# A graph-attention kernel on eight cores: six row tiles clamped on their way out of the turning banks, and new orders on four engines

**Profiler page.** One profiled execution on the slowest core, in us unless ns is written; L12 is line 12 of the kernel. 1 busy time (PEld: TensorE's weight loads), 2 busy tenths in 40 slices (PEclk: granted clock), 3 DMA queues, 4 the chain that ended last, 5 costly groups with the idle time before them and its releaser, 6 DMA issues.

```text
span 58.8 us, 1047 instructions; the slowest of 8 cores (57.1 to 58.9 us)
## 1 busy us (share of the span) xinstructions
PE 51.8 (88%) x300; PEld 44.7 (76%) x300; DVE 45.2 (77%) x138; ACT 41.0 (70%) x81; POOL 36.8 (63%) x75
## 2 busy tenths in 40 slices
PE   2999999999996999999997999999999679999100
PEld 2999959878784877766885998998889479997000
DVE  4627026999998997499959999949899999977500
ACT  1700448679796698994599999999929999953000
POOL 4101622355888899799999956999876018881300
PEclk9999999999999999999999999999999999999995
DMA  0697799789999999989999999960000000000081
GB/s 0 197 234 125 240 333 323 268 283 376 323 327 323 358 364 323 295 307 354 354 323 334 368 351 290 340 279 28 0 0 0 0 0 0 0 0 11 20 336 29
DMA packets 3548, 12.37 MB, mean 210 GB/s; under 512 B 338, under 2 KB 338, under 8 KB 2770
## 3 DMA queue, kind: packets, MB, share of 16 engines
q1 hardware_dynamic: 3536, 12.26, 64.0%
q10 hardware_dynamic: 2, 0.00, 0.0%
HBM read 11.73 MB, written 0.52 MB: 208 GB/s over the span
## 4 chain that ended last, share of the span: by engine, by line
DMA 44%; SPq 24%; PE 11%; issue 7%; DVE 6%; DVEq 0%
DMA adj_sb<-adj 44%; SPq L352 9%; PE turn_bank L1223 8%; SPq L347 6%; SPq L342 4%; DVE adj_sb L811 2%; PE score_bank L1263 2%; DVE low_parts L927 2%; SPq L366 2%; SPq L360 2%; DVE out_sb L902 1%; SPq L356 1%; PE query_bank L1254 1%; PE small_bank L1254 1%; DVE off_bound L817 0%
## 5 line engine op out<-in xcount | busy, mean ns | idle before, releaser
L811 DVE TENSOR_SCALAR_CACHE_REDUCE adj_sb<-adj_sb 128x1024 f32<-128x1024 f32 (+1 forms) x8 | 13.9, 1749 | 2.0 <-DMA adj_sb<-adj 2.0
L630 ACT ACTIVATE adj_sb<-adj_sb,off_bound 128x1024 f32<-128x1024 f32 (+1 forms) x8 | 12.5, 1573 | 1.1 <-DVE off_bound L817 1.1
L407 POOL TENSOR_TENSOR rstd<-var_eps,half 128x2 f32<-128x2 f32 (+1 forms) x6 | 5.2, 867 | 7.6 <-DVE minus_mean L780 7.4
L764 DVE BATCH_NORM_STATS2 moments<-xk 128x6 f32<-128x256 f32 x16 | 5.7, 413 | 4.3 <-DMA xk<-x_keys 4.3
L1223 PE MATMUL turn_bank<-high_parts,h_hi 128*128 128x256 f32 x20 | 6.0, 301 | 1.0 <-DVE low_parts L927 1.0
L430 POOL TENSOR_TENSOR h_lo<-xk,h_hi 128x512 fp32r<-128x512 f32 x5 | 6.3, 1305 | 0.0
L799 DVE CUSTOM_DVE_ANT_0 adj_sb<-score_bank,adj_sb 128x512 f32<-128x512 f32 x8 | 5.5, 685 | 0.8 <-PE score_bank L1164 0.6
L1223 PE MATMUL turn_bank<-low_parts,h_hi 128*128 128x256 f32 x20 | 5.6, 282 | 0.0
L1223 PE MATMUL turn_bank<-high_parts,h_lo 128*128 128x256 f32 x20 | 5.6, 282 | 0.0
L1094 PE MATMUL query_bank<-warm 128*128 128x128 f32 x20 | 4.6, 429 | 1.0 <-DVE warm L745 1.0
L622 ACT ACTIVATE adj_sb<-adj_sb,bound 128x512 f32<-128x512 f32 (+1 forms) x6 | 5.1, 861 | 0.3
(11 more groups left out here) (140 smaller groups left out, 135.9 us busy)
## 6 DMA issues: line engine op xcount, KB each, us to landing
adj_sb<-adj SPq DMA_DIRECT2D x6, 1024.0 KB, 21.4
adj_sb<-adj SPq DMA_DIRECT2D x4, 512.0 KB, 11.9
xk<-x_keys SPq DMA_DIRECT2D x3, 512.0 KB, 8.8
prep_sb<-prep SPq DMA_DIRECT2D x2, 288.0 KB, 4.9
xk<-x_keys SPq DMA_DIRECT2D x2, 256.0 KB, 4.7
out<-out_sb SPq DMA_DIRECT2D x2, 256.0 KB, 2.7
wv_sb<-wv_bv SPq DMA_DIRECT2D x1, 384.0 KB, 17.9
xo<-x_small SPq DMA_DIRECT2D x1, 256.0 KB, 10.4
```

What stands on the lines that cost most here:

```text
L407: pool.tensor_tensor(rstd[:, s], var_eps[:, s], half[:, 0:1].broadcast_to([P, len(t)]), ALU.pow).then_inc(root_step[g], 1)
L630: act.activation(s, s, ACT.Exp, bias=off_bound[:, t:t + 1], scale=-OFF_SCALE, accum_out=sums[:, t, n:n + 1]).then_inc(off_summed[t], 1)
L764: last = dve.bn_stats(moments[:, i, :], x_tile(i))
L811: dve.tensor_scalar(a, a, 1.0, None, ALU.mult, ALU.min, accum_out=off_min[:, i, k:k + 1]).then_inc(off_done[i], 1)
```

**Old kernel.**

| | before |
|---|---|
| time, median of 3 runs | 60.99 us (60.78 to 62.24) |
| profiled execution's own time | 61.15 us |
| its span on the page's core | 58.8 us (cores: 57.1 to 58.9) |
| PE busy | 51.8 us (88%) |
| DVE busy | 45.2 us (77%) |
| ACT busy | 41.0 us (70%) |
| POOL busy | 36.8 us (63%) |
| granted TensorE clock, mean of each core | 0.988 to 1.000 |
| DMA | 12.37 MB, mean 210 GB/s |

**Task.**

```python
h = jnp.maximum(_layernorm(x, axis=-1), 0.0)          # x: 4096 x 256
# _L0_gnn_ref(h, b=adj, edge_encoding=adj, ...), rows of h beyond 2048 too
query, key, value = h @ Wq.T + bq, h @ Wk.T + bk, h @ Wv.T + bv
a = jnp.where(mask, query @ key.T * scale, 0.0)       # mask: same graph
scores = (a + b + edge_encoding) * jnp.where(mask, 1.0, -1000000.0)
out = x + (jax.nn.softmax(scores, axis=-1) * mask) @ value
```

**Patch.** Groups 2, 3 and 4 each have two tiles whose rows were normalised and clamped at zero by DVE (group 2) or POOL (groups 3 and 4) before TensorE turned them. Now TensorE turns these six tiles unclamped: the copies out of the turning banks clamp (ACT with Relu, DVE with a maximum inside its subtraction), and POOL clamps the rows in SBUF later. POOL also takes the small moment steps of groups 1 and 2 and the rounding of one pair of rows, DVE copies the first turned group, the first of the two big off-graph rows is loaded in two halves, and the lists of all four engines are put in another order.

```diff
     NORM_ON_POOL = (0, 0, 0, 2, 2, 0)
+    LATE_RELU = (2, 3, 4)
+    OFF_LOADS = (2, 1)
+    RELU_ORDER = (3, 4, 2)
-    MOMENTS_ON_POOL = (3, 4, 5)
+    MOMENTS_ON_POOL = (1, 2, 3, 4, 5)
...
             for t in range(BT):
-                load_rows(t, t, slice(OFF, N)).then_inc(off_in[t], 16)
+                for i, s in enumerate(HALVES if OFF_LOADS[t] > 1 else (slice(OFF, N),)):
+                    load_rows(t, t, s).then_inc(off_in[t][i], 16)
...
+                def round_rows(p):                       # POOL
...
+                    pool.tensor_copy(h_hi[:, split_slice(p), :], h_pair(p)).then_inc(h_hi_ready[p], 1)
...
-                    pool.wait_ge(pool_norm, sum(NORM_ON_POOL[:g + 1]))
-                    s = slice(GROUPS[g][-n], GROUPS[g][-1] + 1)
+                    if g not in LATE_RELU:
+                        pool.wait_ge(pool_norm, sum(NORM_ON_POOL[:g + 1]))
+                        clamp(g)
+                def clamp(g):
+                    s = slice(GROUPS[g][-2], GROUPS[g][-1] + 1)
+                    if g in LATE_RELU:
+                        pool.wait_ge(turned[g], 1)
                     pool.tensor_scalar(xk[:, s, :], xk[:, s, :], BIG, 0.0, ALU.min, ALU.max
                                        ).then_inc(pool_h_ready, 1)
...
                 normalise(4)                             # POOL's list
+                root(5)
                 split_turned(3)
-                root(5)
+                clamp(3)
+                clamp(4)
                 split_turned(4)
+                round_rows(6)
+                clamp(2)
+                split_rows(1)
+                split_rows(7)
                 split_rows(6)
+                mask_small(0)
                 split_rows(4)
+                mask_small(1)
                 split_rows(5)
-                split_rows(7)
-                split_rows(1)
-                mask_small(0)
-                mask_small(1)
                 shift_rows()
...
-                        last = act.copy(hT_hi[:, i, turned_cols(g)],
-                                        turn_bank[g % 2][i][:, 0:len(t) * P])
+                        last = act.activation(hT_hi[:, i, turned_cols(g)],
+                                              turn_bank[g % 2][i][:, 0:len(t) * P],
+                                              ACT.Relu if g in LATE_RELU else ACT.Copy)
...
                 normalise(0)                             # ACT's list
                 take_G()
-                keep_turned(0)
                 take_bias()
                 normalise(1)
                 act.wait_ge(w_ready, 1)
                 take_query(0, Q_32, q_32_ready)
                 keep_turned(1)
+                round_query()
                 normalise(2, slice(0, 2))
                 round_rows(1)
-                round_query()
+                take_spread()
+                round_turned(2)
                 normalise(3)
-                round_turned(2)
-                take_spread()
...
                 keep_turned(5)
-                exp_big(1, 0)
-                exp_big(1, 1)
+                exp_off(0, 1)
                 exp_big(0, 0)
                 exp_big(0, 1)
+                exp_big(1, 0)
                 take_query(1, Q_small, q_small_ready)
+                exp_big(1, 1)
                 take_probs(1)
                 exp_big(0, 2)
                 exp_big(1, 2)
+                take_probs(2)
+                exp_small(0)
+                take_probs(4)
                 exp_off(1, 0)
+                exp_off(0, 0)
+                take_probs(5)
                 exp_off(1, 1)
-                take_probs(5)
+                take_probs(6)
                 exp_small(1)
-                exp_small(0)
-                take_probs(6)
-                exp_off(0, 1)
-                exp_off(0, 0)
-                take_probs(4)
+                exp_off(2, 1)
+                exp_off(2, 0)
+                exp_off(3, 1)
+                factors(0)
                 take_small_probs()
-                exp_off(2, 0)
-                exp_off(2, 1)
-                factors(0)
                 exp_off(3, 0)
-                exp_off(3, 1)
                 factors(1)
...
+                    if g in LATE_RELU:                   # DVE, split_turned
+                        dve.scalar_tensor_tensor(out=hT_lo[:, i, s], in0=full, scalar=0.0, in1=high,
+                                                 op0=ALU.max, op1=ALU.subtract).then_inc(hT_ready[g], 1)
...
+                    if g in LATE_RELU:                   # DVE, normalise: no clamp
+                        return
...
+                keep_turned(0)                           # DVE's list
                 stats_of(2)
                 variance_of(2)
                 stats_of(3)
                 variance_of(3)
                 normalise(2, slice(2, 4))
                 stats_of(4)
-                score(0, 1)
+                split_query()
                 variance_of(4)
-                split_query()
+                score(0, 0)
                 split_turned(2, 0)
                 split_turned(2, 1)
-                score(0, 0)
...
                 weigh(1)
                 take_rows(0)
-                take_rows(1)
                 sum_in(1)
                 divide(1)
+                take_rows(1)
                 finish_small(OT - 2)
...
-                    if NORM_ON_POOL[g]:                  # TensorE, turn
-                        pe.wait_ge(pool_h_ready, sum(n > 0 for n in NORM_ON_POOL[:g + 1]))
+                    if NORM_ON_POOL[g] and g in LATE_RELU:
+                        pe.wait_ge(pool_norm, sum(NORM_ON_POOL[:g + 1]))
...
                 spread_weights()                         # TensorE's list
+                scores_plain(0)
+                turn(2)
                 scores_plain(1)
-                turn(2)
-                scores_plain(0)
+                scores_high(1, 0)
                 turn(3)
+                scores_low(1, 0)
+                turn(4)
                 scores_high(1, 1)
                 scores_low(1, 1)
-                scores_high(1, 0)
-                scores_low(1, 0)
-                turn(4)
+                scores_high(2, 0)
+                scores_low(2, 0)
                 scores_high(2, 1)
                 scores_low(2, 1)
-                scores_high(2, 0)
-                scores_low(2, 0)
-                scores_high(3, 1)
-                scores_low(3, 1)
                 turn(5)
                 scores_high(3, 0)
                 scores_low(3, 0)
+                scores_high(3, 1)
+                scores_low(3, 1)
                 queries(1)
                 turn_probs(0)
                 turn_probs(1)
+                scores_small()
                 turn_probs(2)
                 turn_probs(3)
-                scores_small()
                 attend(0)
...
                 values_small()
+                attend(2)
                 turn_small()
-                attend(2)
                 attend(3)
```

More of the change, by code:

```diff
@@ L210, in build_program @@
         adj_in = [sem(f"adj_in{c}") for c in range(NC)]
-        off_in = [sem(f"off_in{t}") for t in range(BT)]
+        off_in = [[sem(f"off_in{t}{i}") for i in range(OFF_LOADS[t])] for t in range(BT)]
         small_in = [[sem(f"small_in{t}{i}") for i in range(2)] for t in range(ST)]
@@ L351, in load_rows @@
                 a = NC * BLOCK + n * P * H
-                return sp.dma_start(adj_sb[:, i, s], adj[a:a + P * H].rearrange("(p k) -> p k", p=P))
+                rows = adj[a:a + P * H].rearrange("(p k) -> p k", p=P)
+                return sp.dma_start(adj_sb[:, i, s], rows[:, s.start % H:(s.stop - 1) % H + 1])
             load_x(0)
@@ L424, in split_turned @@
                                            hT_hi[:, i, s].bitcast(F32), ALU.subtract).then_inc(hT_ready[g], 1)
+                def round_rows(p):
+                    t = 2 * p
+                    for g, group in enumerate(GROUPS[:SMALL]):
+                        if t in group:
+                            pool.wait_ge(h_ready[g], len(group) - NORM_ON_POOL[g])
+                            if g in RELU_ORDER and t == group[-2]:
+                                pool.wait_ge(pool_h_ready, RELU_ORDER.index(g) + 1)
+                    pool.tensor_copy(h_hi[:, split_slice(p), :], h_pair(p)).then_inc(h_hi_ready[p], 1)
                 def split_rows(p):
@@ L583, in keep_turned @@
                     for i in range(KEPT[g]):
-                        last = act.copy(hT_32[:, KEPT_AT.index(g), i, 0:len(t) * P],
-                                        turn_bank[g % 2][i][:, 0:len(t) * P])
+                        last = act.activation(hT_32[:, KEPT_AT.index(g), i, 0:len(t) * P],
+                                              turn_bank[g % 2][i][:, 0:len(t) * P],
+                                              ACT.Relu if g in LATE_RELU else ACT.Copy)
                     last.then_inc(hT_32_ready[g], 1)
@@ L601, in round_rows @@
                             act.wait_ge(h_ready[g], len(group) - NORM_ON_POOL[g])
```

(82 more changed lines are left out.)

**Estimate beforehand.** The prediction took TensorE to bound the kernel, with only its waits (1.3, 0.5 and 0.3 us) to win; it counted only the 0.5 us, so 60.99 - 0.5 = 60.5 us, range 59.6 to 61.5.

**Effect.** The kernel now needs 1.5% more time.

The changed kernel took 61.92 us (median of 10 runs, 61.61 to 62.32) where the kernel before took 61.45 us in the same series (10 runs, 60.72 to 62.37). Some executions ran in a slower state (the kernel before in up to 66.58 us), so all that is given as of runs compared leaves these out, the medians do not, and the profiles of e1_tail_back, e4_tail_alone and e5_tail_and_factors are of such executions (63.28, 64.25 and 62.17 us). The ratio of the runs compared is 1.0146, 95% interval 1.0089 to 1.0203: slower, by 0.9 us of 61. The prediction was 60.5 us, range 59.6 to 61.5.

The account below looks back on a forecast made before the run.

Parts of the forecast that it names:

- TensorE bounds the kernel, and all that can be won is its waits: From group 2's turn (16.5 us) to the last product (54.1 us) TensorE hardly stops; only its waits, 2.1 us, can be won.
- the other way: At the end, DVE's division delays its second copy; last products wait 1.5 to 2 us, time 62.4 us; no separate chance.
- The 0.5 us ahead of the turn of group 3 should go: TensorE's 0.5 us wait there goes, since ACT rounds group 2 earlier and a first product fits ahead of that turn.
- the wait of 0.3 us ahead of the probabilities: TensorE's 0.3 us wait there was counted as no gain, since ACT's exponentials are reordered and a small wait may stay.
- The wait for group 2 stays, gain and loss cancel: TensorE's 1.3 us wait stays: DVE's 0.50 us clamp goes, but POOL's moment steps delay the root by about 0.4 us.
- POOL's added row work has slack: POOL's added row work has time ahead of the sums using it, within TensorE's unbroken 9.31 us late in the chain.

Follow-up runs that it names:

- e1_tail_back: Changed kernel with DVE's second copy of the row sums back ahead of the small rows' sum and division; ratio 1.0221 to the kernel before.
- e4_tail_alone: Kernel before with only DVE's second copy of the row sums moved behind the small rows' division; ratio 1.0224 to the kernel before.
- e5_tail_and_factors: Changed kernel with DVE's second copy back ahead of the division and ACT's first factors ahead of the last two off-graph exponentials; ratio 0.994 to the kernel before.

**Why the prediction was wrong.**

**Main cause.** The loss is made at the end of the program, by the new order of two engines' last calls together with code that never runs. DVE's second copy of the row sums now stands behind the division of the small rows, so it comes 2.1 us behind the first copy instead of 0.7, and TensorE's last products, which need it, take 2.39 us instead of 1.89. ACT's first factors come 1.2 us later, behind one more exponential, which moves GpSimd's bias additions beside that division. DVE ends 0.5 us later after the small rows' products (3.85 instead of 3.35 us). The program has a second path, for any other graph pointer, which this input never runs. At the end the four engines go past that path's code, and in both kernels five loads of instructions per core run there among the output stores; with the late end the time beyond the longest span grew from some 2.2 to 2.9 us. Four measurements bear this:

- The exchange of the copy and the division alone, put into the kernel before, cost 2.2% (interval 1.0 to 3.4%).
- With only the copy put back in the changed kernel, and the factors still late, it took 1.0221 of the time before.
- With the copy put back and the factors earlier it took 0.994 of the time before (0.9884 to 0.9996).
- With the second path's code left out there is no such load at the end, and the changed kernel (0.9806 of the time before) is no slower than the one before without that path (0.9852), though DVE still ends 0.5 us later in it.

So one late call was enough for a loss, and without the second path's code the late end cost nothing. The late factors alone in the kernel before were not run.

**"TensorE bounds the kernel, and all that can be won is its waits": this step failed.** The sum 60.99 - 0.5 = 60.5 took the last products, and everything behind them, as fixed. Neither was. The last products took 0.5 us more (2.39 instead of 1.89 us) for a wait that stood in no term of the sum and only in the other way below; behind them, from TensorE's last work to DVE's, it is 0.59 us in both kernels. And the time outside the longest span, which the sum took as a constant, grew by some 0.7 us. A part of the distance is the starting figure: the kernel before took 61.45 us where it was compared, and 60.99 where the sum began.

**"The 0.5 us ahead of the turn of group 3 should go": right, and mostly given back.** The wait is gone on all eight cores, and so is the wait of 0.3 us ahead of the probabilities, for which the prediction counted nothing. But the turn of group 4 was moved up too and now waits 0.2 to 1.0 us (mean 0.5) for ACT's rows. From the turn of group 2 to the first sum of rows TensorE won 0.13 us in the mean. Moving the turn of group 4 behind four more products only moved the wait, to the low part that GpSimd makes (mean 0.5 us). With both late calls put back the kernel took some 0.4 us less than the one before (60.9 and 61.3 us); that this lies near the forecast 0.5 us does not bear the step out, as that stretch had won 0.1 us there too.

**"The wait for group 2 stays, gain and loss cancel": right.** From the landing of the rows to that turn it took 5.2 us instead of 5.1, and on the core whose rows the prediction read ACT's tiles began 0.3 us later after the landing, where it had 0.4. With the moment steps back on DVE it took 5.05 us, and the time was no lower (1.0193 of the time before).

**"POOL's added row work has slack": right, but it did not cover what came late.** No sum of rows waited for GpSimd, and ahead of its division of the big rows it stood idle for 1.5 to 3.2 us, until ACT's factors were there. What the step left out is the bias additions behind those factors. They ended 1.1 us later and ran beside DVE's division, where steps of 0.16 us took up to 0.67 us. The Trainium skill, "SBUF — State Buffer", "SBUF: two separate sides", says that a DVE operation with two SBUF inputs and a GpSimd operation that reads SBUF take a port pair in turn, each for its whole length; the trace agrees (0.60 us beside the additions, 0.16 us where they had ended, and the reciprocal, with one input, 0.17 us in both).

**The other way that the prediction named** was the division ahead of the second copy, at 62.4 us. That was the right place by the wrong account. ACT's last exponentials did come a little earlier (the factors behind them at 50.8 us instead of 51.3, in the mean), and the first factors were held by ACT's own order and not by GpSimd's shift: on all cores ACT was busy right up to them. It had the last products waiting 1.5 to 2 us; they waited 0.1 to 0.55 us on seven cores, since the small rows' products and the four last products that need only the first copy stood between, and the rest of the loss came from the time beyond the span.

**What the copy alone showed.** With only the copy put back in the changed kernel the last products waited no more, but the time was 1.0221 of the time before: the division, still beside the additions, held the small rows, and in the profiled execution (63.28 us) the second store landed in up to 4.4 us instead of 3.1. So putting back one of the two late calls is not enough.

**What stays open.** Which engine each load of instructions belongs to is not in the trace. Nor does the time beyond the longest span simply follow from when the last load starts. It was 1.8 us without loads at the end; 2.1 to 2.25 us in the kernel before, where the last load starts 0.3 us ahead of the span's end; and 2.9 us in the changed kernel, where it starts 0.2 us behind it (means of eight cores). But with both stores issued together it started 0.3 us ahead again, and the time beyond was still 2.9 us. That the loads belong to it is shown by taking away the second path's code, loads and all, not load by load.

**What to carry to other kernels.**

When the busy engine's waits are all that a reorder may win, look past its last instruction too: which engine ends last, what it waits for, what is stored then, and whether time less the longest span is the same before and after. Small steps on VectorE are not free to place: beside GpSimd's row additions steps of 0.16 us took up to 0.67 us here. A second path that never runs still cost the kernel before 1.5% and the changed one 3.4%, and only with it was the late end a loss; so measure the order of the last calls with such a path in place.

**What the runs showed of the hardware.**

- Leaving out code that is never executed made the kernel before faster by 1.5% (ratio 0.9852, interval 0.975 to 0.9954), and the changed kernel by 3.4% (0.9806 against 1.0146, in different series). In the profile page of the whole kernel before the two queues of instruction loads had 4 and 6 loads, and without the second path 2 and 3:

```profile
q8 instruction: 4, 0.07, 0.4%
q14 instruction: 6, 0.05, 0.3%
```

```profile
q14 instruction: 3, 0.02, 0.2%
q8 instruction: 2, 0.03, 0.2%
```

  The Trainium skill, "Runtime: NRT & Kernel Launch", "Instruction fetch mechanics", says that a taken branch beyond what is loaded makes the engine fetch its target first. The trace agrees in so far as the five loads of the end are gone when the branch's code is.
- One of these loads can come after the span's end, where no other row is: on seven of eight cores in the changed kernel, on one in the kernel before. In the changed kernel, core 0 with a span of 58.7 us, traffic from 58.7 to 60 us:

```profile
q14 instruction: 1, 0.01, 2.4%
```

- A store of 256 KB landed in 2.1 to 2.6 us on the eight cores where no instruction load ran at the end (both kernels without the second path), and in 2.5 to 3.4 us beside the loads (both kernels with it). But with both stores issued together, beside the same five loads, it landed in 2.3 to 2.7 us, so the loads alone do not set it.
